# One piece's scan beside the end of the last piece, the preparation of the next and the later layers

## The chip, the cores and the metric

The kernel runs on one core of a Trainium2 chip. The metric is the device time of one execution in microseconds (us): the median of several runs. A core has five engines that run their own instruction lists and meet through semaphores: TensorE (PE in the profile, its weight loads PEld), VectorE (DVE), ScalarE (ACT), GpSimd (POOL) and SyncE (SP), which issues the DMAs.

## The reference

Eight images of 192 channels by 48 x 48 pass through four layers, all in fp32. Cut to what matters:

```python
# layer 0: projection, 3x3 depthwise convolution, selective scan over the 2304 tokens, norm, gate
xin, z = split(x_hwc @ in_proj_w.T)            # 192 -> 2 x 384
u      = silu(conv3x3(xin) + conv_b)
dt_low, B, C = split(u @ x_proj_w.T)           # 12, 16, 16
delta  = softplus(dt_low @ dt_proj_w.T + dt_proj_b)
h[t]   = exp(delta[t] * A) * h[t-1] + (delta[t] * u[t]) * B[t]   # 384 channels x 16 states
y      = sum over states of h[t] * C[t], + u * D_param
out    = (layer_norm(y) * ln_g + ln_b) * silu(z)
x      = x + instance_norm(fuse_w @ (out @ out_proj_w.T) + fuse_b)
# layer 1: pooled weights, masked depthwise 3x3 (four taps)
# layer 2: norm, 2-D Fourier transform, small MLP per frequency, inverse; then norm and MLP 192-768-192
# layer 3: norm, sedenion product over 4x4 windows, GELU, projection; then norm and MLP 192-768-192
```

## The kernel before

**Pieces.** Layer 0 goes over an image in six pieces of eight image rows, 384 tokens each, with 384 channels as three groups of 128 partitions. A piece has three steps. `prepare` (L427) makes the projection on PE, the convolution (nine taps, on DVE for two or three of the groups, on PE with diagonal weights for one of them where `conv_shared` says so), u, the 44 rows of dt, B and C, and delta = softplus as Abs, Exp and Ln on ACT with an add and a maximum on DVE; B and C go to a DRAM scratch. `scan` (L571) runs 24 steps n: two of the 16 states of one group of channels each. In a step ACT makes two exponentials (L604), DVE multiplies delta times u by B for both states (L614), runs two recurrences (`tensor_tensor_scan`, L631) and multiplies by C (L619), POOL keeps the last column as the state of the next piece (L644), and PE adds the two states into a PSUM bank through an identity matrix (L652). The rows of B and C come by DMA (L587), broadcast to 128 partitions, for three steps at a time. `finish` (L659) adds u times D, takes mean and variance over the channels with a matrix of ones, norms, gates by silu(z), projects and stores the result.

**Order by dues.** Every engine's program of a stage is a generator that yields *dues*, numbers from 0 to 1. `merged` (L47) sorts the instructions of several stages that run side by side by their dues into one list for each engine; the list is fixed when the program is built, and each engine runs its list in order, waiting at each semaphore. `together` (L172) makes one block of side-by-side stages, with a barrier of all engines at its end. `in_sequence` (L150) puts stages one after another inside a block, each with a share of the dues, with a drain and a barrier of the engines between two of them.

**Blocks.** `setup_and_layer_0` runs layer 0 of the first image alone, in eight blocks: the setup with prepare of piece 0, then for each piece its scan beside finish of the piece before and prepare of the piece after, then finish of the last. Here a second set of memory in the arena and two sets of three PSUM banks (`k.alone`) are used. Then a loop of seven turns (`later_layers`) has six blocks a turn. In block j the part of the later layers of image b that `CUTS` names runs beside piece j of layer 0 of image b + 1:

```python
side_by_side.append(k.in_sequence(
    piece, *(prepare(k, nxt, j, k.beside[j]), scan(k, nxt, j, k.beside[j]), finish(k, j, k.beside[j]))))
```

The three steps of a piece run one after another, with the shares of the dues in `SHARES[j][1]`; `SHARES[j][0]` has those of the later layers' stages. In the loop layer 0 has PSUM banks 5 to 7 and the later layers banks 0 to 4. After the loop the later layers of the last image run alone in six blocks.

**The later layers by block.** Block 1: instance norm and layer 1, the move to token-major, the row transforms, 2 of 13 frequency chunks. Block 2: 8 chunks. Block 3: 3 chunks, rows back, norm, 2 MLP chunks. Block 4: 4 MLP chunks, norm, the sedenion transform, products and transform back. Block 5: corrections. Block 6: projection, norm, 6 MLP chunks. A frequency chunk has steps of two matmuls with a GELU between them: PE fills one of three banks (L1186), ACT empties it (L1210), PE adds into one of two other banks (L1200), which DVE copies out at a chunk's end (L1217).

Of the kernel before, what the change touches and what calls it, by code (L numbers as in the profile page):

```python
# [128 lines left out]
class Core:  # L129
# [69 lines left out]
    def even(self):  # L199

        if self.parity:
# [7 lines left out]
             w2=[48, 4, C], b2=[96, 2, 4], fc1b=[128, 1], fc2v=[128, 2], fc2b=[1, 1],  # L209
             m1=[96, 2, FF], m1b=[128, NF], m2=[128, NF, C], rows=[96, 5, C], lnv=[96, 6, 2], signs=[96, 16, 16], f1=[96, 2, FF], f1b=[128, NF],  # L210
# [131 lines left out]
def setup_sedenion(k):  # L342
# [6 lines left out]
    prod = ar[0:96, 17920:18176].rearrange("p (k j) -> p k j", k=16)  # L349

    def sync(sp):
        yield 0
        sp.dma_start(ws, d["wsed"]).then_inc(loaded, 16)
        yield .4
        sp.wait_ge(w_ready, 1)
        sp.dma_start(d["w_minus"], ws2).then_inc(stored, 16)
        yield .95
        sp.wait_ge(w_ready, 2)
        sp.dma_start(d["w_hat"], ws).then_inc(stored, 16)
        yield 1  # L360
        sp.wait_ge(stored, 32)

    def vector(dve):
# [5 lines left out]
        for mo in range(2):  # L369
# [3 lines left out]
            link(nc.vector.tensor_tensor(prod, k.t["signs"][:], v, ALU.mult))  # L373
# [40 lines left out]
class PieceMemory:  # L414

    def __init__(self, loads_ahead, conv_shared, **parts):  # L420
        self.loads_ahead, self.conv_shared = loads_ahead, conv_shared
        self.x, self.u, self.delta, self.du, self.bc, self.banks = (parts[n] for n in ("x", "u", "delta", "du", "bc", "banks"))
        self.y, self.rstd, self.sz, self.tot, self.fo = (parts[n] for n in ("y", "rstd", "sz", "tot", "fo"))
        self.next = None


def prepare(k, b, j, mem):  # L427
# [38 lines left out]
    def tensor(pe):  # L466
        yield .02
        if mem.loads_ahead == 0 or j == 0:
            pe.wait_ge(loaded, 16)
        for m in range(ND):  # L470
            for kc in range(2):
                last = nc.tensor.matmul(bank[m][:, 0:n_tok], k.t["w_in"][:, kc, m * 128:m * 128 + 128],
                                        mem.x[:, kc, off:off + n_tok], start=kc == 0, stop=kc == 1)
            last.then_inc(in_mm, 1)

        for tap in range(9 if mem.conv_shared else 0):
            yield .12 + .3 * tap / 9
# [9 lines left out]
        yield .6  # L487
        for m in range(ND):
            pe.wait_ge(copied, m + 1)
            pe.wait_ge(u_done, min(ND, m + 1 + ND - n_dve))  # L490
            last = nc.tensor.matmul(bank[0][0:R + 2 * NS, 0:TT], k.t["w_xp"][:, m, :], mem.u[:, m, :],
                                    start=m == 0, stop=m == ND - 1)
        last.then_inc(xp_mm, 1)
        yield .65
        pe.wait_ge(xp_done, 1)
        for m in range(ND):
# [1238 lines left out]
```

## Time and profile before

| | |
|---|---|
| median of 3 runs | 10675.05 us (10657.68 to 10682.98) |
| profiled execution | 10669.16 us, its span 10667.4 us |
| layer 0 of the first image, 8 blocks | 0 to 875 us of the span |
| loop, 7 turns of 6 blocks | 875 to 9905 us |
| later layers of the last image, 6 blocks | 9905 to 10667 us |
| busy: PE, DVE, ACT, POOL | 7890 (74%), 7155 (67%), 4621 (43%), 909 (9%) us |
| mean granted TensorE clock | 0.858 |

Busy times are of whole instructions; matmuls are pipelined and their ends are modelled, so that PE may be busy without being at its peak. An fp32 matmul has two records. The granted clock has two levels, 1.2 and 2.4 GHz; 1.00 is the higher. The third turn of the loop (3457.6 to 4747.8 us) is taken as the example: its blocks end where SP clears the semaphores of the block before.

### The profile page before, as it was taken

Reading aid. Unit: us, or ns where it says so; the run is one execution under the profiler, and the core shown is the slowest. Engines: PE = TensorE matmul, PEld = TensorE weight load, DVE = VectorE, ACT = ScalarE, POOL = GpSimd, SP = SyncE. Lnnn points to the kernel's source line nnn. Section 1 sums busy time; section 2 is a strip of 40 time slices with the busy share of each in tenths; the row PEclk is TensorE's granted clock in tenths of the full one; section 3 lists DMA queues with packets and bytes.
Section 4 is the critical chain, followed back from the end, with each engine's and each line's share of the span. In section 5 each row is a group of like instructions: output and inputs, shape, how many; then the busy total and the mean of one; then the engine's idle time right before and its main releaser. Section 6 shows DMA issues by size and latency. Waiting matters only on the chain. (4 is left out here: it accounts for less than half of the span.)

```text
span 10667.4 us, 85212 instructions
## 1 busy us (share of the span) xinstructions
PE 7890.3 (74%) x29504; PEld 4989.2 (47%) x29504; DVE 7154.9 (67%) x10607; ACT 4620.8 (43%) x7285; POOL 909.2 (9%) x1262
## 2 busy tenths in 40 slices
PE   4665876858778587776778687786877868778678
PEld 2222445634456344553446444464445634456457
DVE  6997567766686776767666676667667775577232
ACT  2443643446424473245633455334643446434321
POOL 1110000100000010000100010000100100001000
PEclk6877988979889898888988889888998989879889
DMA  2112112121121111121111121112111121121110
GB/s 81 58 58 63 33 41 61 45 58 44 38 60 47 48 57 34 52 53 53 51 42 44 53 59 40 52 42 59 44 41 51 53 65 33 41 58 47 32 31 21
DMA packets 194902, 517.82 MB, mean 49 GB/s; under 512 B 15966, under 2 KB 74986, under 8 KB 188666
## 3 DMA queue, kind: packets, MB, share of 16 engines
q1 hardware_dynamic: 194458, 512.17, 17.6%
q8 instruction: 246, 4.03, 0.2%
q14 instruction: 198, 1.62, 0.1%
HBM read 434.25 MB, written 77.86 MB: 48 GB/s over the span
## 5 line engine op out<-in xcount | busy, mean ns | idle before, releaser
L652 PE MATMUL psum<-scan_work,ident 128*128 128x384 f32 x4608 | 2008.7, 564 | 1215.9 <-DVE scan_work L619 1213.9
L631 DVE TENSOR_TENSOR_SCAN scan_work<-decay,state,scan_work 128x384 f32<-128x384 f32 x2304 | 2211.3, 1001 | 1.8
L652 PEld LDWEIGHTS psum<-scan_work,ident 128*128 128x128 f32 x4608 | 894.9, 210 | 2108.0 <-DVE scan_work L619 1506.4
L604 ACT ACTIVATE decay<-delta,A 128x384 f32<-128x384 f32 x2160 | 1141.2, 603 | 710.5 <-DVE scan_work L631 637.6
L644 POOL COPY state<-scan_work 128x2 f32<-128x2 f32 x1152 | 879.2, 763 | 6551.7 <-DVE scan_work L631 6551.7
L614 DVE TENSOR_TENSOR scan_work<-delta_u,b_and_c 128x768 f32<-128x768 f32 x1080 | 1009.8, 935 | 430.7 <-DMA b_and_c<-bc_scratch 419.6
L619 DVE TENSOR_TENSOR scan_work<-scan_work,b_and_c 128x768 f32<-128x768 f32 x1152 | 1100.7, 955 | 82.1 <-POOL state L644 10.8
L1200 PE MATMUL psum<-arena,fc_idft 128*96 128x368 f32 (+1 forms) x2400 | 977.4, 491 | 129.2 <-ACT arena L1210 128.6
L1210 ACT ACTIVATE arena<-psum,fc1b 128x368 f32<-128x368 f32 (+1 forms) x1200 | 654.7, 566 | 792.6 <-PE psum L1186 766.7
L1186 PE MATMUL psum<-arena,dft_fc 96*128 96x368 f32 (+1 forms) x2400 | 969.4, 489 | 20.6 <-SPq L166 8.8
L1436 PE MATMUL psum<-arena 96*96 96x144 f32 x6016 | 819.5, 295 | 125.0 <-PEq L175 124.4
L1436 PEld LDWEIGHTS psum<-arena 96*96 96x96 f32 x6016 | 796.5, 170 | 205.3 <-issue 177.6
L1186 PEld LDWEIGHTS psum<-arena,dft_fc 96*128 96x128 f32 x2400 | 468.2, 197 | 375.9 <-issue 41.6
L1200 PEld LDWEIGHTS psum<-arena,fc_idft 128*96 128x96 f32 x2400 | 392.2, 167 | 503.8 <-ACT arena L1210 201.7
L1076 DVE TENSOR_TENSOR arena<-psum,arena 96x192 f32<-96x192 f32 x384 | 133.3, 347 | 616.2 <-PE psum L1050 616.1
L1037 PE MATMUL psum<-arena,m 96*128 96x384 f32 x1152 | 446.4, 543 | 47.4 <-DVEq L166 34.2
L548 DVE SCALAR_TENSOR_TENSOR u<-conv_in,conv_w,u 128x384 f32<-128x384 f32 x832 | 453.4, 606 | 0.1
L1037 PE MATMUL psum<-arena,f 96*128 96x384 f32 x1152 | 424.2, 514 | 32.7 <-DVEq L166 27.8
L604 ACT ACT_TABLE_LOAD x317 | 406.7, 1283 | 28.9 <-PEq L175 19.9
L1050 PE MATMUL psum<-m,arena 128*96 128x192 f32 x2304 | 402.7, 331 | 11.9 <-DVEq L166 11.9
L1050 PEld LDWEIGHTS psum<-m,arena 128*96 128x96 f32 x2304 | 380.9, 166 | 50.0 <-issue 21.2
L1050 PE MATMUL psum<-f,arena 128*96 128x192 f32 x2304 | 395.1, 326 | 8.7 <-DVE arena L1076 8.7
(200 smaller groups left out, 9222.5 us busy)
## 6 DMA issues: line engine op xcount, KB each, us to landing
b_and_c<-bc_scratch SPq DMA_DIRECT2D x384, 768.0 KB, 5.3
arena<-w_hat_scratch SPq DMA_DIRECT2D x8, 2304.0 KB, 12.9
arena<-w_minus_scratch SPq DMA_DIRECT2D x40, 432.0 KB, 4.1
arena<-fused_scratch SPq DMA_DIRECT2D x8, 1728.0 KB
arena<-in_x SPq DMA_DIRECT2D x8, 1728.0 KB
spec_in_scratch<-arena SPq DMA_DIRECT2D x48, 288.0 KB, 3.7
arena<-spec_out_scratch SPq DMA_DIRECT2D x16, 864.0 KB, 10.0
residual_scratch<-arena SPq DMA_DIRECT2D x8, 1728.0 KB, 7.8
```

The costliest lines, as they stand in the source:

```text
L604: nc.scalar.activation(k.a[:, n % (2 * ND), sub, :], mem.delta[:, m, :], ACT.Exp, scale=k.A[:, at:at + 1]).then_inc(decay, 1)
L614: nc.vector.tensor_tensor(k.hw[:, n % 3, :, :], mem.du[:, m, :].unsqueeze(1).to_broadcast([128, 2, TT]), k.bc[:, p % 2, 0, :, :], ALU.mult ...
L619: nc.vector.tensor_tensor(k.hw[:, n % 3, :, :], k.hw[:, n % 3, :, :], k.bc[:, (n // ND) % 2, 1, :, :], ALU.mult).then_inc(times_c, 1)
L631: nc.vector.tensor_tensor_scan(k.hw[:, n % 3, sub, :], k.a[:, n % (2 * ND), sub, :], k.hw[:, n % 3, sub, :], k.state[:, at:at + 1], ALU.mu ...
L644: nc.gpsimd.tensor_copy(k.state[:, m * NS + 2 * p:m * NS + 2 * p + 2], k.hw[:, n % 3, :, TT - 1]).then_inc(kept, 1)
L652: last = nc.tensor.matmul(mem.banks[m][:, 0:TT], k.t["ident"][:], k.hw[:, n % 3, sub, :], start=p == 0 and sub == 0, stop=p == NS // 2 - 1 ...
L1037: last = nc.tensor.matmul(k.P[:, n % 3, 0:Q], t[w1][:, kc, m * 128:m * 128 + 128], src[:, kc, 4 * (begin + j):4 * (begin + j) + 4, :].rear ...
L1050: last = nc.tensor.matmul(k.P[0:96, 3 + n % 2, 0:C], k.hid[:, j % 2, m, w * 96:w * 96 + 96], t[w2][:, m, :], start=m == 0, stop=m == NF - 1)
L1186: nc.tensor.matmul(k.P[:, n % 3, 0:cols], k.G[:, s, g * 128:g * 128 + 128], k.Rb[:, c0:c0 + cols], start=True, stop=True).then_inc(hid_mm, 1)
L1200: nc.tensor.matmul(k.P[0:96, 3 + j % 2, 0:cols], k.V[:, s, g, :], k.fh[:, n % NB, 0:cols], start=(s == 0 and g == 0), stop=(s == ns - 1 an ...
L1210: nc.scalar.activation(k.fh[:, n % NB, 0:cols], k.P[:, n % 3, 0:cols], ACT.Gelu, bias=k.t["fc1b"][:, 0:1]).then_inc(gel, 1)
L1436: last = nc.tensor.matmul(k.P[0:96, n % 5, q * NW:q * NW + NW], k.wsed[:, kc, i ^ kk, mo * 96:mo * 96 + 96], k.cw[:, kc, i, :], start=m == ...
```

## The change

In the loop block j holds the scan of piece j beside finish of piece j - 1, then prepare of piece j + 1, and the later layers as before. In the first block piece 0 is prepared first (15% of the dues), then its scan runs beside prepare of piece 1. In the last block the scan of piece 5 runs beside finish of piece 4 (80%), and finish of piece 5 follows (19%). In blocks 2 to 5 finish has 45% of the dues and prepare 50%, and the scan's 24 steps are spread over the whole block.

- Memory: three pieces' x, and two sets of u, delta and delta times u stand outside the arena; the ring of decay factors is four steps deep instead of six; y, the gates and rstd have memory of their own; w2 and the sign table are loaded when needed.
- PSUM: the scan has banks 5 to 7; prepare and finish have bank 4 alone in the loop (banks 0 to 2 in the setup) and use it again and again, each fill behind the emptying of the last; the later layers have banks 0 to 3, so that their rings go from five to four banks, the MLP's first from three to two, and the frequency sums from two to one.
- The convolution of one group of channels is on PE in every piece (before: in pieces 0, 2, 3 and 5 of the loop).
- softplus: the maximum is a Relu on ACT into delta-u's place, instead of an add of the bias on DVE.
- finish: mean and variance add the three groups in PSUM, instead of two adds on DVE before each matmul; y is made at the scan's end.
- The end of a block loads B and C of the next scan's first steps and makes the exponentials of its first two steps, as a scan before starts with these. The x of the next piece is loaded a block ahead.

```diff
+    def beside(self, *stages):
+
+        def program(name):
+            return lambda eng: merged([st[name](eng) for st in stages if name in st])
...
+    CONV, XP, DT = ND, ND + 1, ND + 2
+    emptied = [(copied, m + 1) for m in range(ND)] + [(u_done, 1), (xp_done, 1)] + [(soft, 2 * m + 2) for m in range(ND)]
+
+    def bank(use):
+        return work[use % len(work)]
+
+    def bank_free(pe, use):
+        if use >= len(work):
+            pe.wait_ge(*emptied[use - len(work)])
...
+            dt = bank(DT + m)[:, 0:TT]
+            nc.scalar.activation(piece.delta[:, m, :], dt, ACT.Abs, bias=v[:, DT_B, m:m + 1]).then_inc(soft, 1)
+            nc.scalar.activation(piece.du[:, m, :], dt, ACT.Relu, bias=v[:, DT_B, m:m + 1]).then_inc(soft, 1)
...
-        for m in range(ND):
-            yield .7 + .02 * m
-            dve.wait_ge(soft, m + 1)
-            nc.vector.tensor_scalar(mem.du[:, m, :], dt_bank[m][:, 0:TT], v[:, DT_B, m:m + 1], None, ALU.add).then_inc(delta, 1)
...
+        if following is not None:
+            yield .985
+            sp.wait_ge(following.bc_out, 16)
+            sp.wait_ge(times_c, N - ND)
+            bc_load(sp, following, 0, bc_next)
+            yield 1
+            sp.wait_ge(bc_next, 16)
...
-            if g >= 2 * ND:
-                act.wait_ge(scanned, 2 * (g + DG - 2 * ND))
+            if g >= DEEP:
+                act.wait_ge(scanned, 2 * (g + DG - DEEP))
...
+        if following is not None:
+            yield .99
+            act.wait_ge(following.delta_done, 1)
+            act.wait_ge(scanned, 2 * (N - DEEP + AHEAD))
+            for n in range(AHEAD):
+                exponential(following, n, decay_next)
...
+        for m in range(ND):
+            last = nc.tensor.matmul(bank(MEAN)[:, 0:TT], k.ones[:], y[:, m, :], start=m == 0, stop=m == ND - 1)
+        last.then_inc(mean_mm, 1)
...
+        for m in range(ND):
+            yield .4 + .05 * m
+            bank_free(pe, Z + m)
...
-                if n >= 3:
-                    pe.wait_ge(act_done, n - 2)
+                if n >= 2:
+                    pe.wait_ge(act_done, n - 1)
...
-            if j >= 2 and s == 0 and g == 0:
-                pe.wait_ge(got, j - 1)
-            nc.tensor.matmul(k.P[0:96, 3 + j % 2, 0:cols], k.V[:, s, g, :], k.fh[:, n % NB, 0:cols],
+            if j >= 1 and s == 0 and g == 0:
+                pe.wait_ge(got, j)
+            nc.tensor.matmul(k.P[0:96, 3, 0:cols], k.V[:, s, g, :], k.fh[:, n % NB, 0:cols],
...
-SHARES = (((9.6, 23.3, 4.0, 17.5, 45.6, 0.0), (6.9, 29.1, 45.4, 15.2, 3.4)),
-          ((3.6, 96.4, 0.0), (1.1, 24.3, 47.2, 26.5, 0.9)),
-          ((1.9, 56.5, 13.6, 8.8, 8.5, 10.7), (0.0, 15.9, 47.9, 25.9, 10.3)),
-          ((1.0, 52.2, 5.2, 8.3, 26.0, 7.3), (1.6, 21.1, 39.5, 21.6, 16.2)),
-          ((2.3, 97.7, 0.0), (4.5, 29.7, 48.6, 17.2, 0.0)),
-          ((0.0, 24.0, 10.4, 65.6, 0.0), (2.2, 32.9, 39.6, 22.3, 2.9)))
+SHARES = (((9.6, 23.3, 4.0, 17.5, 45.6, 0.0), (15, 82, 3)),
+          ((3.6, 96.4, 0.0), ()),
+          ((1.9, 56.5, 13.6, 8.8, 8.5, 10.7), ()),
+          ((1.0, 52.2, 5.2, 8.3, 26.0, 7.3), ()),
+          ((2.3, 97.7, 0.0), ()),
+          ((0.0, 24.0, 10.4, 65.6, 0.0), (80, 19, 1)))
...
+    if j == 0:
+        first, = k.sems(1)
+        start, then = prepare(k, piece, work, first), prepare(k, k.pieces[1], work, loaded)
+        return [fetch(k, nxt, piece, first), load,
+                k.in_sequence((0,) + shares[:2] + (shares[2],), start,
+                              k.beside(scan(k, piece, None, k.pieces[1]), k.in_sequence((0, 95, 5), then)))]
+    ended = finish(k, k.pieces[j - 1], work)
+    if j + 1 < NT:
+        coming = prepare(k, k.pieces[j + 1], work, loaded)
+        return [load, scan(k, piece, k.pieces[j - 1], k.pieces[j + 1], begun=True), k.in_sequence((0, 45, 50, 5), ended, coming)]
+    main = scan(k, piece, k.pieces[j - 1], None, begun=True)
+    return [k.in_sequence((0,) + shares[:2] + (shares[2],), k.beside(main, ended), finish(k, piece, work))]
...
-            side_by_side.append(k.in_sequence(
-                piece, *(prepare(k, nxt, j, k.beside[j]), scan(k, nxt, j, k.beside[j]), finish(k, j, k.beside[j]))))
+            side_by_side += piece_streams(k, nxt, j, piece, [k.P[:, 4, :]])
```

## Rows read from the trace of the kernel before

**Rows 1.** Windows, blocks 1 to 6: us; PE, PEld, DVE, ACT, POOL busy; clock, DMA.
```profile
3457.60:3687.40 229.80, 124.56 (x355) 63.85 (x356) 171.65 (x251) 103.68 (x151) 17.98 (x31) 0.77 0.25 64
3687.40:3887.70 200.30, 179.15 (x533) 95.90 (x534) 121.47 (x153) 134.74 (x203) 18.38 (x26) 0.96 0.14 41
3887.70:4110.30 222.60, 158.72 (x503) 88.87 (x503) 148.46 (x253) 107.16 (x157) 19.65 (x26) 0.87 0.15 42
4110.30:4357.60 247.30, 171.78 (x631) 111.80 (x631) 176.49 (x246) 86.15 (x150) 14.74 (x26) 0.81 0.20 55
4357.60:4533.70 176.10, 153.69 (x901) 124.92 (x901) 122.97 (x157) 47.23 (x79) 19.55 (x26) 0.94 0.14 40
4533.70:4747.80 214.10, 185.10 (x742) 129.31 (x742) 147.97 (x261) 108.07 (x180) 20.76 (x29) 0.91 0.18 48
```

**Rows 2.** Windows: scan stretch of block 2, and the sum over all six.
```profile
3732.60:3839.40 106.80, 93.39 (x277) 50.37 (x276) 89.61 (x100) 77.11 (x115) 17.97 (x24) 0.95 0.21 62
...
sum 665.10, PE 498.66 PEld 301.17 DVE 589.87 ACT 330.55 POOL 107.76; mean PE 83.11 PEld 50.20 DVE 98.31 ACT 55.09 POOL 17.96
```

**Rows 3.** Waits, whole span: waiter, awaited, us in total, times, longest.
```profile
DVE scan_work L614 <- DMA b_and_c<-bc_scratch: 447.7, 48, 18.7
```

**Rows 4.** Windows, later layers alone, by stages in order of time.
```profile
9904.90:9980.20 75.30, 9.95 (x68) 9.58 (x68) 41.01 (x79) 19.45 (x22) 0.37 (x2) 0.52 0.21 47
9980.20:10010.70 30.50, 14.44 (x24) 5.77 (x24) 18.21 (x34) 5.88 (x13) 0.00 (x0) 0.61 0.29 73
10010.70:10044.80 34.10, 33.19 (x97) 18.28 (x98) 1.07 (x2) 14.78 (x25) 0.00 (x0) 0.91 0.26 42
10044.80:10165.00 120.20, 119.30 (x385) 67.33 (x386) 4.29 (x8) 54.43 (x96) 0.00 (x0) 1.00 0.04 10
10203.30:10237.50 34.20, 11.40 (x24) 5.17 (x24) 16.22 (x61) 1.31 (x2) 0.00 (x0) 0.62 0.31 59
10237.50:10250.40 12.90, 8.35 (x48) 7.37 (x48) 12.41 (x29) 6.12 (x13) 0.00 (x0) 0.50 0.00 1
10286.20:10349.90 63.70, 62.34 (x288) 49.20 (x288) 12.77 (x48) 15.20 (x25) 0.00 (x0) 1.00 0.00 1
10371.00:10391.50 20.50, 0.00 (x0) 0.00 (x0) 20.39 (x16) 0.00 (x0) 0.00 (x0) 0.50 0.52 116
10391.50:10430.80 39.30, 18.16 (x129) 17.95 (x130) 20.39 (x16) 5.80 (x12) 0.00 (x0) 0.72 0.23 60
10430.80:10526.80 96.00, 95.22 (x752) 94.97 (x752) 6.64 (x12) 0.16 (x1) 0.00 (x0) 0.97 0.00 1
10526.80:10555.00 28.20, 19.41 (x96) 16.37 (x96) 16.60 (x72) 12.71 (x35) 0.00 (x0) 0.84 0.28 64
10567.60:10667.40 99.80, 96.31 (x432) 75.35 (x432) 8.51 (x25) 22.17 (x37) 0.00 (x0) 0.97 0.06 18
```

**Rows 5.** Windows, layer 0 alone: a scan block, and the last finish.
```profile
374.80:496.80 122.00, 73.94 (x166) 33.85 (x166) 111.02 (x136) 51.70 (x83) 22.35 (x25) 0.83 0.20 57
848.10:875.40 27.30, 12.74 (x28) 5.84 (x28) 10.88 (x17) 8.99 (x14) 0.23 (x2) 0.75 0.04 11
```

**Rows 6.** Lines, kept apart by shape: operands, count, busy us, mean ns, idle before.
```profile
L552 DVE TENSOR_SCALAR delta_u<-psum,vec 128x384 f32<-128x384 f32 x135 | 80.9, 614 | 275.2 <-ACT delta L526 274.4
```

**Rows 7.** Windows: block 1 before its scan; block 6 after its scan.
```profile
3457.60:3534.10 76.50, 27.70 (x102) 16.86 (x102) 47.22 (x69) 29.59 (x34) 0.66 (x6) 0.63 0.22 52
...
4704.90:4747.80 42.90, 36.74 (x173) 28.52 (x171) 14.10 (x27) 15.91 (x23) 0.26 (x3) 0.99 0.09 28
```

**Rows 8.** Timeline in block 2: start, us, what, [idle before]; ACT, then PE.
```profile
3781.64 1.28 ACT L604 ACT_TABLE_LOAD   x1
3782.93 2.13 ACT L604 ACTIVATE decay<-delta,A 128x384 f32<-128x384 f32 x4
3785.08 1.28 ACT L1210 ACT_TABLE_LOAD   x1
...
3787.00 0.86 PE L1200 MATMUL psum<-arena,fc_idft 128*96 128x368 f32 x2 [0.97 <-ACT arena L1210]
```

**Rows 9.** Page, costliest groups: the table loads ahead of the scan's exponentials.
```profile
L604 ACT ACT_TABLE_LOAD x317 | 406.7, 1283 | 28.9 <-PEq L175 19.9
```

More of the change, by code:

```diff
@@ L487, in tensor @@
         yield .6
-        for m in range(ND):
[L489 to L495, printed above, removed]
-        for m in range(ND):
-            nc.tensor.matmul(dt_bank[m][:, 0:TT], k.t["w_dt"][:, m * 128:m * 128 + 128], k.xp[0:R, :],
+        for n, m in enumerate((ND - 1, *range(n_dve))):
+            pe.wait_ge(u_done, n + 1)
+            if n == 0:
+                bank_free(pe, XP)
+            last = nc.tensor.matmul(bank(XP)[0:R + 2 * NS, 0:TT], k.t["w_xp"][:, m, :], piece.u[:, m, :],
+                                    start=n == 0, stop=n == ND - 1)
+        last.then_inc(xp_mm, 1)
+        for m in range(ND):
+            yield .66 + .04 * m
+            if m == 0:
+                pe.wait_ge(xp_done, 1)
+            bank_free(pe, DT + m)
+            nc.tensor.matmul(bank(DT + m)[:, 0:TT], k.t["w_dt"][:, m * 128:m * 128 + 128], k.xp[0:R, :],
                              start=True, stop=True).then_inc(dt_mm, 1)
@@ L637, in vector @@
             outputs(n)
+        for m in range(ND):
+            yield (N + .6 + .3 * m) / END
+            dve.wait_ge(summed, N - ND + m + 1)
+            if m == 0 and before is not None:
+                dve.wait_ge(before.out_mm, 2)
+            nc.vector.scalar_tensor_tensor(k.y[:, m, :], piece.u[:, m, :], v[:, D_PAR, m:m + 1], piece.acc[m][:, 0:TT],
+                                           ALU.mult, ALU.add).then_inc(y_done, 1)
     def gpsimd(pool):
@@ L651, in tensor @@
             for sub in range(2):
-                last = nc.tensor.matmul(mem.banks[m][:, 0:TT], k.t["ident"][:], k.hw[:, n % 3, sub, :],
+                last = nc.tensor.matmul(piece.acc[m][:, 0:TT], k.t["ident"][:], k.hw[:, n % 3, sub, :],
                                         start=p == 0 and sub == 0, stop=p == NS // 2 - 1 and sub == 1)
@@ L702, in tensor @@
[L702 to L725 removed]
+            dve.wait_ge(z_done, m + 1)
@@ L727, in scalar @@
+            nc.vector.tensor_tensor(y[:, m, :], y[:, m, :], sz[:, m, :], ALU.mult).then_inc(gate, 1)
     def scalar(act):
         for m in range(ND):
-            yield .06 + .02 * m
+            yield .15 + .03 * m
+            act.wait_ge(cent, m + 1)
+            nc.scalar.activation(sz[:, m, :], y[:, m, :], ACT.Square).then_inc(sq, 1)
+        yield .38
+        act.wait_ge(var_mm, 1)
+        nc.scalar.activation(rs, bank(VAR)[:, 0:TT], ACT.Sqrt, bias=k.eps[:]).then_inc(root, 1)
+        for m in range(ND):
+            yield .45 + .05 * m
@@ L746, in scalar @@
             act.wait_ge(out_mm, mo + 1)
-            nc.scalar.activation(fo[:, mo, :], mem.banks[(2, 0)[mo]][0:96, 0:TT], ACT.Identity,
+            if mo == 0:
+                act.wait_ge(gate, ND)
+            nc.scalar.activation(fo[:, mo, :], bank(OUT + mo)[0:96, 0:TT], ACT.Identity,
                                  bias=k.t["vec192"][:, 0, mo:mo + 1]).then_inc(out, 1)
```

410 lines of the change are left out of this document (203 added, 207 removed).

## The prediction

> **What bounds the kernel now.** I read the windows of one turn of the loop first. Its six blocks take 229.8, 200.3, 222.6, 247.3, 176.1 and 214.1 us, together 1290.2, and the loop runs seven times. In no block is an engine full: DVE is busy 889 of 1290 us, PE 973 [rows 1]. The reader should then split each block at its scan. The six scan stretches take 665.1 us, with DVE busy in 590 of them; outside them DVE works only 889 - 590 = 299 of 625 us [rows 1, 2]. So DVE carries the scan stretches, and the rest is the chains of prepare and finish with the later layers beside them. A scan also starts late: DVE waits 447.7 us for the first B and C rows of 48 pieces, 9.3 us each [rows 3]. PE is no free resource either. With the later layers alone the eight frequency chunks take 120.2 us and PE is busy in 119.3 of them at granted clock 1.00, the full 2.4 GHz; the corrections take 96.0 with 95.2 [rows 4].
>
> **The loads of a piece.** In the scan stretch of the second block DVE is busy 89.6 us over 100 instructions; less four copies of some 0.54 that is 87.6, or 3.65 us for each of 24 steps [rows 2]. A finish is 10.9 us of DVE in 17 instructions, and a block of scan, finish and prepare without later layers 111.0 [rows 5], which leaves 111.0 - 87.6 - 10.9 = 12.5 for prepare. On PE one record of 368 columns takes 119.3/385 = 0.31 us back to back at full clock, so 0.324 for 384 columns [rows 4]. A scan step has 4 records, 1.3 us.
>
> **What is removed and added.** Prepare gives its three bias adds (0.61 us each [rows 6]) to ACT as Relu: -1.8 on DVE, and about +1.8 on ACT, taking the same width at the same price. Finish gives four adds to two accumulating matmuls: -2.3 on DVE, +1.3 on PE. Two of six pieces move nine convolution taps from DVE to PE: -5.5 and 18 x 0.324 = +5.8 us. A piece then has 87.6 + 8.6 + 10.7 = 107 us of DVE and 31 + 10.4 + 13.6 = 55 us of PE. These savings are some 36 us of DVE a turn; they are not the change's size. The w2 load and the earlier x load lie beside other transfers and cost nothing unless the queue blocks: SP is in order, so a late B and C row would cost DVE up to 9.3 us [rows 3].
>
> **What is moved.** Each engine runs one list, ordered by due. Where engines meet, none can run past the other, so I take each stage of the later layers with the share of scan steps that its dues now hold (26 steps' worth over the block, 24 real), and charge the slower engine. Where one engine alone is full I divide by 0.95; where two are near full by 0.87 to 0.93. In the second block's scan stretch now, DVE and PE are both close: 89.6 busy, and (277 - 92) x 0.31 + 92 x 0.324 = 87 of 106.8, 0.82 to 0.84, lead-in included [rows 2].
>
> Block 1. Piece 0 is still prepared first. The stretch that now holds prepare, the norm and the move to tokens takes 76.5 us [rows 7]; 7 steps come into it, 25.5 us: 102. Row transforms: DVE 18.2 + 20.4 + 5 of convolution = 43.7, so 46. Two frequency chunks: PE 33.2 + 15 + 4 = 52, so 55. Tail 5, for the next piece's first B and C rows, which now load at a block's end (between 0 and 9.3 [rows 3]; taken in the middle, as SP may reach that load early). **208**, now 229.8.
> Block 2. PE 119.3 + 31.2 + 10.4 + 13.6 = 174.5. ACT feeds the same matmuls, so 0.87: 201. The frequency sums keep one PSUM bank of two: at seven or eight chunk ends PE waits for DVE's 0.54 us copy, 0.8 with the handing over: +6. **207**, now 200.3: no gain.
> Block 3. Three chunks with 15 steps: DVE 69, PE 70, so 78. Rows back: DVE 16.2 + 13 + 7 = 36, chain 34.2, so 40. Norm 12.4 + 8.4, so 23. Two MLP chunks, half of 62.3 on PE, with transposed remnants 34 + 5, so 41. End and tail 13. **195**, now 222.6.
> Block 4. Four MLP chunks with 13.6 steps: PE 62.3 + 17.8 + 13 = 93, so 100. Norm about 12.5 + 8, with its store 25. Transform 20.4 + 8 + 4.5, so 35. Products: 20.4 + 25 + 5 of DVE behind the chain of its matmuls, 58. End and tail 8. **226**, now 247.3.
> Block 5. PE 95.2 + 55.2 = 150.4, at 0.92 with the tail 165. **165**, now 176.1.
> Block 6. Project 16.6 + 28.6 + 1.6 = 47, so 49; norm 27, so 29; the MLP to 80% of the dues 67 + 25 of PE = 92, so 99; finish of piece 5 beside the rest 43, as its stretch of 42.9 has now [rows 7]; 2 at the end. **222**, now 214.1: the steps that lay beside PE's long MLP now lie beside project and norm, where DVE is the slower.
> (The stage loads are those of the later layers alone [rows 4].)
>
> Sum 1223 against 1290.2: -67 a turn, -470 in seven. Layer 0 alone: DVE 107 of now 111 in 122 us [rows 5]; four blocks at 116, the next 3 less and the first 2: -27. The last image alone: twelve chunk ends at 0.8, +10. The profiled execution has a span of 10667.4 in 10669.2 us, 6 under the median of 10675.05. 10667 - 470 - 27 + 10 + 2 = **10182, say 10180 us**.
>
> **Where a rule speaks against it.** Prepare and finish have 13 uses of PSUM a piece, and their banks go from three to one in the loop. With one, TensorE waits till ACT or DVE has emptied it, and the later layers' matmuls queue behind that wait. The shortest is one ACT instruction, 0.53 us (2.13 for four); the longest lies behind a group of exponentials between two table loads, 1.28 + 2.13 + 1.28 = 4.7. Now, with three banks for the frequencies, such a group costs PE 0.97 us [rows 8]. Eleven of the 13 are handings over: 11 x 0.5 to 11 x 4.7 = 6 to 52 us a piece on PE. I take the part that is late near the lower end, about 10 in blocks where PE is late (it is in the factors 0.87 to 0.93), since the dues put each fill behind its emptying and DVE-bound stretches hide it. The Trainium skill (Perfetto Trace Analysis, Optimizing Tensor Performance) wants independent matmul groups to rotate through different banks so that emptying one overlaps the next; by it this change would lose what it gains, which is the first rival.
>
> The second price is ACT's. 317 table loads stand before exponentials [rows 9], of at most 12 groups x 48 = 576; spread over the block, nearly every group may need one, and the later layers one back: up to 2 x 259 x 1.283 = 665 us of ACT. The exponentials start 0.01 us after the load's end [rows 8], so I price a switch at 1.28. The Trainium skill (ScalarE: Activation LUTs, What ACT_TABLE_LOAD costs) gives 1283 ns and 1380 ns of drain, 2.66 in all; by that the same switches would be 1380 us. The row shows no such gap.
>
> **Rivals.**
> Slower: the single bank. If each of 11 handings over waits half a group of exponentials, 2.5 us, in the four blocks of six where PE is late at least half the time, a turn gains 110: 1223 + 110 = 1333, 7 x 43 = +300, about 10,970 us. It decides from 67/44 = 1.5 us a handing over. For: in-order PE, ACT busy 134.7 of 200.3 in block 2 [rows 1]. Against: ACT has 47 of 176 in block 5, and three of six blocks have DVE late for long. Chance 0.15, of it 0.03 within the bound of no change.
> Small gain: table loads. If half of the 665 us of ACT falls on PE's path, 10,180 + 330 = 10,510. Chance 0.15.
> Large gain: engines run ahead of each other over stage borders, so every stage reaches 0.97 and the tails vanish: some 1135 a turn, -1090 in all, 9580. Against: DVE reaches 89.6 of 106.8 in a stretch that is its own [rows 2]. Anything under 9850: 0.12.
> That it doesn't overlap as it says (scan steps bunched at a block's end behind prepare's waits) would leave the blocks at their present lengths, about 10,670, and lies within the chance of no change.
> The forecast, 9850 to 10,480, keeps 0.58.
>
> **The numbers.** A measurement here can tell about 0.2%, 21 us, from no change. Range 9750 to 10,640: the forecast's own, all of the table loads and the upper end of the large gain, 0.8 in all; the single bank lies above. Faster 0.58 + 0.15 + 0.12 = 0.85, same 0.03, slower 0.12.
>
> **What would show it.** Blocks of a turn near 208, 207, 195, 226, 165, 222: the first, third and fourth shorter by 20 to 30, the second and sixth no shorter. DVE's wait for B and C rows falls from 448 us to that of the eight first pieces, 75. DVE's busy time in a turn falls from 889 to about 853 us, its share rises from 69 to 70%. Table loads before exponentials rise from 317 towards 576. Wrong it is if PE's waits for ACT at the lines of prepare and finish come to over 1.5 us each, if block 6 shortens (then engines do run ahead over stage borders), or if DVE stays under 65%.

## The result, and the profile after

The changed kernel takes **10485.54 us** (median of 3 runs, 10481.66 to 10490.58) against 10675.05: a ratio of **0.9826**, 95% interval 0.9803 to 0.9848, or 190 us less. The direction was as forecast and the time lies in the range, but the forecast was 10,180: 190 us came of 495. The interval is clear of no change.

The windows of the six blocks of the same turn come first; they answer [rows 1] and have its columns (us; PE, PEld, DVE, ACT, POOL busy; clock; DMA).

```profile
3371.60:3621.30 249.70, 150.99 (x369) 75.70 (x370) 172.64 (x255) 112.13 (x164) 25.24 (x30) 0.72 0.24 61
3621.30:3822.20 200.90, 186.52 (x559) 100.87 (x560) 111.53 (x138) 136.89 (x207) 19.42 (x25) 0.97 0.14 41
3822.20:4027.10 204.90, 157.33 (x511) 89.76 (x511) 143.83 (x247) 105.58 (x160) 15.05 (x25) 0.89 0.17 46
4027.10:4257.70 230.60, 167.75 (x639) 110.10 (x639) 171.98 (x240) 90.49 (x156) 34.69 (x25) 0.81 0.21 59
4257.70:4410.60 152.90, 150.60 (x927) 123.29 (x928) 113.51 (x142) 52.63 (x85) 23.73 (x26) 1.00 0.15 46
4410.60:4644.00 233.40, 190.12 (x744) 131.41 (x744) 138.74 (x244) 110.37 (x178) 16.63 (x28) 0.92 0.15 42
sum 1272.40, PE 1003.31 PEld 631.13 DVE 852.23 ACT 608.09 POOL 134.75; mean PE 167.22 PEld 105.19 DVE 142.04 ACT 101.35 POOL 22.46
```

The removed work is gone as planned: DVE's 889 us of a turn are now 852 [rows 1]. Yet the turn is only 18 us shorter. Block 1 has become 20 us *longer*, and so has block 6; block 5 runs at clock 1.00 with PE busy in 150.6 of 152.9 us. The same over all blocks, in us, means of the seven turns:

| | block 1 | 2 | 3 | 4 | 5 | 6 | turn | layer 0 alone | last image |
|---|---|---|---|---|---|---|---|---|---|
| before | 230.6 | 200.5 | 221.7 | 247.1 | 176.5 | 213.6 | 1289.9 | 874.5 | 762.5 |
| forecast | 208 | 207 | 195 | 226 | 165 | 222 | 1223 | 847.5 (-27) | 772.5 (+10) |
| after | 247.9 | 200.8 | 205.8 | 230.5 | 153.2 | 233.2 | 1271.5 | 821.8 | 765.5 |
| after less forecast | +40 | -6 | +11 | +4.5 | -12 | +11 | +48.5 | -26 | -7 |

Seven turns of +48.5 are 340; less 26 and 7 that is 307, and by 306 us the forecast was too low (10,180 against 10,485.5). So the miss lies in the turns. Block 1 alone has 40 of the 48.5 us; blocks 3, 4 and 6 have 26.5, and blocks 2 and 5 take 18 back.

Then the waits of the whole span (waiter, awaited, us in total, times, longest). The first line answers [rows 3].

```profile
DVE scan_work L658 <- DMA b_and_c<-bc_scratch: 53.0, 15, 6.5
DVE bn_parts L837 <- DMA arena<-in_x: 207.7, 8, 27.5
...
PE psum L704 <- DVE scan_work L663: 1017.1, 348, 9.9
PE psum L1253 <- ACT arena L1263: 172.0, 106, 4.1
PE psum L1090 <- ACT arena L1121: 77.9, 55, 3.2
PE psum L520 <- ACT delta_u L550: 36.7, 28, 2.1
PE psum L743 <- ACT scan_rstd L783: 32.0, 28, 2.8
PE psum L743 <- ACT gates L787: 31.3, 34, 2.5
```

DVE's 448 us of waiting for B and C rows have become 53. A new wait has appeared, for the instance norm's load of x: 207.7 us in eight times. One of them, 27.5, is in the last image, where the kernel before had it too (once, 21.6); the other seven, some 26 us each, are new, one in each turn. L1253 and L1090 are the matmuls of the frequencies and of the MLP, which wait for GELU; L520 and L743 are handings over of the one bank in prepare and finish, 1.3, 1.1 and 0.9 us each time that PE waits. With all lines of these waits added, DVE waits 2549 us for PE where it was 1562, and PE 1171 for DVE where it was 1640: the bound has moved towards PE.

### The profile page after: what moved, and what is told of

Same layout as the page of the kernel before. It is cut to its first block and busy times, and to the rows that moved or that the text cites. A ratio compares the mean times of both kernels' runs of the same rounds, so it can differ in the third digit from the quotient of the medians.

```text
span 10488.5 us, 86078 instructions
## 1 busy us (share of the span) xinstructions
PE 8082.1 (77%) x30140; PEld 5085.3 (48%) x30140; DVE 6877.1 (66%) x10145; ACT 4768.0 (45%) x7480; POOL 1085.1 (10%) x1262
## 5 line engine op out<-in xcount | busy, mean ns | idle before, releaser
L704 PEld LDWEIGHTS psum<-scan_work,ident 128*128 128x128 f32 x4608 | 944.7, 217 | 1851.3 <-DVE scan_work L663 1214.9
L696 POOL COPY state<-scan_work 128x2 f32<-128x2 f32 x1152 | 1038.2, 901 | 7533.1 <-DVE scan_work L676 7508.2
L619 ACT ACTIVATE decay<-delta,A 128x384 f32<-128x384 f32 x2304 | 1226.5, 603 | 1163.4 <-DVE scan_work L676 629.2
L658 DVE TENSOR_TENSOR scan_work<-delta_u,b_and_c 128x768 f32<-128x768 f32 x1152 | 1082.5, 940 | 193.1 <-PE psum L704 77.9
L1253 PE MATMUL psum<-arena,fc_idft 128*96 128x368 f32 (+1 forms) x2400 | 977.5, 491 | 173.7 <-ACT arena L1263 172.0
L1489 PEld LDWEIGHTS psum<-arena 96*96 96x96 f32 x6016 | 760.5, 163 | 115.2 <-issue 78.6
L1489 PE MATMUL psum<-arena 96*96 96x144 f32 x6016 | 790.3, 287 | 21.7 <-PEq L183 21.1
L1253 PEld LDWEIGHTS psum<-arena,fc_idft 128*96 128x96 f32 x2400 | 389.2, 167 | 552.7 <-ACT arena L1263 263.8
L1270 DVE COPY arena<-psum 96x368 f32<-96x368 f32 (+1 forms) x104 | 56.0, 538 | 839.1 <-PE psum L1253 839.1
L503 PE MATMUL psum<-conv_in,conv_diagonals 128*128 128x384 f32 x864 | 403.6, 577 | 139.2 <-DVEq L166 68.7
L491 PE MATMUL psum<-x_piece,w_in 96*128 96x384 f32 (+2 forms) x576 | 276.9, 614 | 254.9 <-DVEq L166 156.9
L1090 PE MATMUL psum<-arena,f 96*128 96x384 f32 x1152 | 425.2, 520 | 49.7 <-ACT arena L1121 46.0
L1371 DVE TENSOR_TENSOR arena<-arena 96x1152 f32<-96x1152 f32 x256 | 333.3, 1346 | 154.7 <-ACT arena L1448 99.9
```

The lines of the kernel that those rows point to most:

```text
L619: nc.scalar.activation(k.a[:, n % DEEP, sub, :], of.delta[:, m, :], ACT.Exp, scale=k.A[:, at:at + 1]).then_inc(sem, 1)
L658: nc.vector.tensor_tensor(k.hw[:, n % 3, :, :], piece.du[:, m, :].unsqueeze(1).to_broadcast([128, 2, TT]), k.bc[:, p % 2, 0, :, :], ALU.mu ...
L696: nc.gpsimd.tensor_copy(k.state[:, m * NS + 2 * p:m * NS + 2 * p + 2], k.hw[:, n % 3, :, TT - 1]).then_inc(kept, 1)
L704: last = nc.tensor.matmul(piece.acc[m][:, 0:TT], k.t["ident"][:], k.hw[:, n % 3, sub, :], start=p == 0 and sub == 0, stop=p == NS // 2 - 1 ...
L1090: last = nc.tensor.matmul(k.P[:, n % 2, 0:Q], t[w1][:, kc, m * 128:m * 128 + 128], src[:, kc, 4 * (begin + j):4 * (begin + j) + 4, :].rear ...
L1253: nc.tensor.matmul(k.P[0:96, 3, 0:cols], k.V[:, s, g, :], k.fh[:, n % NB, 0:cols], start=(s == 0 and g == 0), stop=(s == ns - 1 and g == G ...
```

## The experiments

Each is an edit of the changed kernel, unless said; differences "from after" are against its 10485.54 us. The kernel before had medians of 10,661 to 10,675 beside all of them, so a difference from after of less than some 14 us may be none.

**The single bank (e4).** Layer 0 alone, which still has three banks, is given one.

```diff
-    work = [k.P[:, n, :] for n in range(3)]
+    work = [k.P[:, n, :] for n in range(1)]
```

> In the setup, where layer 0 runs alone, finish and prepare have one PSUM bank instead of three, as in the loop. Theory (handing a bank over costs PE about one ACT instruction, and DVE is what is late): the scan blocks stay at 110 to 113 us, the time at 10,486 to 10,500. Rival (each of 11 handings over costs 2.5 us on the path): the blocks go to about 138, the time up by 135, to 10,620.

One run, 10489.98: +4, which can't be told from none. Layer 0 alone takes 836.6 us. That is 15 more than after's 821.8, but the traces of e1, e2, e5, e7, e9 and e11, whose layer 0 alone is unchanged, have 823 to 831 there, so one bank cost 6 to 15 us in that part, 1 to 3 a piece, where the rival had 27. In layer 0 alone DVE is the late engine. For the loop, where PE is late too, the evidence is block 5 (one bank, clock 1.00, 12 us shorter than forecast) and the three waits of about 1 us each above. With these the first rival falls: 1.5 us a handing over was needed on PE's path, in four blocks of six.

**The lead-in (e3).** A scan no longer asks for the next piece's first B and C rows and first exponentials at its end, nor does it find them begun.

```diff
-        return [load, scan(k, piece, k.pieces[j - 1], k.pieces[j + 1], begun=True), k.in_sequence((0, 45, 50, 5), ended, coming)]
-    main = scan(k, piece, k.pieces[j - 1], None, begun=True)
+        return [load, scan(k, piece, k.pieces[j - 1]), k.in_sequence((0, 45, 50, 5), ended, coming)]
+    main = scan(k, piece, k.pieces[j - 1])
```

(And likewise for the first piece and in layer 0 alone.)

> One part is undone: no scan loads the next scan's first B and C rows or makes its first exponentials; each scan begins with its own load. Theory (the lead-in of 9.3 us, less the tail at a block's end, is on the path): layer 0 alone goes from 111 to about 118 us a block, blocks 2 to 6 of a turn lengthen by 4 to 9 us each; 40 blocks at about 7: 10,486 to about 10,765 (10,650 to 10,860). Rival (beside the later layers the lead-in is covered, since DVE is seldom late): the five blocks of layer 0 alone lengthen by 7 each, those of the loop by under 2: 10,500 to 10,570.

10719.08 (10705.10 to 10720.91), ratio to before 1.0045 (1.0029 to 1.0062): +233 from after, as expected. The wait of [rows 3] is back, in its waits:

```profile
DVE scan_work L658 <- DMA b_and_c<-bc_scratch: 387.2, 55, 15.5
```

So this one part is worth 233 us, more than the whole change gains. Without it, scanning beside prepare and finish loses slightly, 45 us.

**SP's list (e1).** In block 1 the store of B and C of the piece being prepared is due at 9.0% of the block, the instance norm's loads at 9.6%. SP issues in that order, and the store waits for x_proj. SP's timeline from the start of block 1, before, then after (start, us, what):

```profile
3457.81 0.36 SPq L567 DMA_DIRECT2D x_piece<-in_x  x1
3458.23 1.60 SPq L771 DMA_DIRECT2D arena<-fused_scratch  x1
3460.02 0.34 SPq L772 DMA_DIRECT2D arena<-in_x  x1
```

```profile
3371.75 1.96 SPq L587 DMA_DIRECT2D x_piece<-in_x  x2
3399.50 0.33 SPq L466 DMA_DIRECT2D bc_scratch<-x_proj  x1
3399.88 0.41 SPq L822 DMA_DIRECT2D arena<-fused_scratch  x1
...
3400.94 0.34 SPq L824 DMA_DIRECT2D arena<-in_x  x1
```

The loads leave 28 us into the block instead of 0.6, behind L466. The experiment puts that store behind them and does nothing else.

```diff
-def prepare(k, piece, work, loaded):
+def prepare(k, piece, work, loaded, store=.6):
...
-        yield .6
+        yield store
         sp.wait_ge(xp_done, 1)
...
-        start, then = prepare(k, piece, work, first), prepare(k, k.pieces[1], work, loaded)
+        start, then = prepare(k, piece, work, first, store=.65), prepare(k, k.pieces[1], work, loaded)
```

> One due is changed: in block 1 of a turn the store of piece 0's B and C (which waits for x_proj) comes behind the loads of fused and x of the instance norm in SP's list, at 9.75% instead of 9.0%; the loads are at 9.6%. Theory (SP's order took the gain of block 1): the loads are issued some 2 us into the block instead of 28, DVE's wait for them falls from 26.7 us to under 8, block 1 falls from 248 to about 222, and the time from 10,486 to about 10,305 (10,270 to 10,360). Rival (the wait is covered: prepare's chain or DVE's scan steps set the block's length anyway): block 1 shortens by less than 8 us, 10,430 to 10,490.

10390.98 (10382.67 to 10397.79), ratio to before 0.9741 (0.9724 to 0.9757): **-95**, about half of what was expected, and between the ranges of theory and rival. Its SP timeline, its norm wait, and the window of block 1 up to the end of the move to tokens:

```profile
3339.02 0.44 SPq L822 DMA_DIRECT2D arena<-fused_scratch  x1
...
3340.11 0.34 SPq L824 DMA_DIRECT2D arena<-in_x  x1
3363.47 0.31 SPq L466 DMA_DIRECT2D bc_scratch<-x_proj  x1
```

```profile
DVE bn_parts L837 <- DMA arena<-in_x: 41.3, 8, 26.9
```

```profile
3336.90:3453.00 116.10, 58.14 (x154) 29.82 (x154) 81.89 (x134) 45.78 (x64) 11.00 (x14) 0.63 0.26 66
```

The wait is nearly gone from the turns, some 2 us each are left (the 26.9 is that of the last image): 166 us less of it, and 95 of time. Block 1 went from 247.9 to 234.8: DVE's idle time was filled only in part. Prepare's chain is still there: in e1 DVE waits 10.0 us in that stretch for softplus on ACT, where after had no such wait.

**Dues of blocks 1, 6 and 4 (e7, e2, e5).** The shares say how much of a block's dues each stage of the later layers holds (and, second, each part of layer 0). e7 gives prepare of the first piece 30% of block 1 where it had 15; e2 takes dues from project and norm in block 6 and gives them to the MLP; e5 gives dues to the MLP in block 4.

```diff
-SHARES = (((9.6, 23.3, 4.0, 17.5, 45.6, 0.0), (15, 82, 3)),
+SHARES = (((9.6, 23.3, 4.0, 17.5, 45.6, 0.0), (30, 67, 3)),
```

```diff
-          ((0.0, 24.0, 10.4, 65.6, 0.0), (80, 19, 1)))
+          ((0.0, 14.0, 6.0, 80.0, 0.0), (80, 19, 1)))
```

```diff
-          ((1.0, 52.2, 5.2, 8.3, 26.0, 7.3), ()),
+          ((1.0, 64.0, 4.0, 6.0, 19.0, 6.0), ()),
```

> In block 1 prepare of piece 0 has 30% of the dues instead of 15, and its scan with prepare of piece 1 has 67 instead of 82. The loads of the instance norm, at 9.6%, then come ahead of prepare's store (18%), and most of the norm (9.6 to 32.9%) lies beside prepare's chain instead of behind it. Theory (block 1 lost its gain since prepare's chain of 40 us now runs with nothing of the later layers beside it): prepare and norm end at about 70 us, the rest as scan and stages in about 145: block 1 falls from 248 to about 215, the time from 10,486 to about 10,255 (10,200 to 10,330), below the run in which the loads alone came first (10,391). Rival (only SP's order mattered): no better than that run, 10,370 to 10,420.

> In block 6 the dues of the later layers' stages are changed alone: project 14 instead of 24, norm 6 instead of 10.4, MLP 80 instead of 65.6, so that 6.5 scan steps instead of 11 lie beside project and norm and 17.5 beside the MLP. Theory (a stage costs its slower engine, and no engine runs past a stage's border): project and norm fall from 77 us to about 60, the MLP up to the scan's end from 113 to 111, then finish of piece 5 beside the rest about 42: block 6 falls from 233 to about 213, the time from 10,486 to about 10,345 (10,310 to 10,400). Rival (engines make up for it across stages, or PE's total load sets the block): block 6 stays at 228 to 238, 10,450 to 10,520.

> In block 4 the dues of the later layers' stages are changed alone: MLP 64 instead of 52.2, norm 4 for 5.2, transform 6 for 8.3, products 19 for 26, so that some 17 scan steps instead of 14 lie beside the MLP, where PE is the slower, and fewer beside norm, transform and products, where DVE is. Theory (a stage costs its slower engine): the MLP stage stays near its 103 us, the stages after it fall from 127 to about 110, block 4 from 230.5 to about 213, the time from 10,486 to about 10,365 (10,320 to 10,410). Rival (DVE's total of some 180 us and the chain set the block, wherever the steps lie): 226 to 233 us, 10,455 to 10,500.

e7: 10352.46 (10344.52 to 10366.18), ratio to before 0.9706 (0.9690 to 0.9722), -133, between the ranges of its theory and its rival; block 1 is 231.4. The later due of that store also puts the loads first, so e7 contains e1, and in block 1 itself it is only 3 us better; block 2 is another 2.6 us shorter than in e1.
e2: 10390.79 (10386.23 to 10391.85), 0.9739 (0.9723 to 0.9756), **-95**, in the range of its theory; block 6 is 219.1, under the 222 of the forecast.
e5: 10513.84 (10510.19 to 10515.86), 0.9856 (0.9839 to 0.9872), **+28** where a gain of 120 was expected, and over the rival's range too. Windows say why, of the two parts of block 4 (the MLP's; the rest), after and then e5:

```profile
4027.10:4129.90 102.80, 97.68 (x376) 68.08 (x377) 64.52 (x110) 51.90 (x78) 7.43 (x14) 0.95 0.14 44
4129.90:4257.70 127.80, 70.06 (x264) 42.02 (x262) 107.46 (x131) 38.59 (x78) 27.26 (x11) 0.71 0.26 71
```

```profile
4024.60:4139.70 115.10, 108.08 (x408) 73.24 (x408) 78.59 (x128) 57.31 (x88) 7.38 (x17) 0.95 0.15 46
4139.70:4259.70 120.00, 53.31 (x232) 34.22 (x231) 93.84 (x114) 34.48 (x71) 23.40 (x8) 0.68 0.26 69
```

DVE had 38 of 102.8 us free in the MLP's part, but PE had 5. Moving dues moves the whole stream of layer 0 with them, not the scan alone: of 32 more records 12 are three scan steps and 20 are prepare's projection and convolution (L491, L503). These 10.4 us more on PE make that part 12.3 longer, and the rest gets only 7.8 shorter, though DVE has 13.6 us less to do in it; that chains of waits hold its length is read from this and not tried. In block 6 the same step pays: in e2 the MLP's part to the end of the scan grows from 109.6 to 121.4, but project and norm, where DVE is the slower, fall from 81.0 to 63.3, and what comes after the scan from 42.8 to 34.7:

```profile
4410.60:4463.40 52.80, 35.82 (x134) 25.24 (x134) 46.05 (x107) 32.19 (x60) 2.79 (x8) 0.87 0.30 79
4463.40:4491.60 28.20, 17.70 (x71) 10.84 (x71) 26.75 (x46) 14.42 (x25) 2.73 (x4) 0.77 0.09 28
4491.60:4601.20 109.60, 101.06 (x387) 69.85 (x388) 56.18 (x75) 51.09 (x73) 10.80 (x12) 0.95 0.12 34
```

```profile
4379.90:4423.30 43.40, 28.68 (x118) 20.88 (x118) 35.34 (x95) 26.27 (x52) 1.57 (x5) 0.88 0.29 78
4423.30:4443.20 19.90, 12.47 (x57) 8.87 (x57) 19.45 (x38) 9.96 (x20) 1.49 (x2) 0.66 0.12 40
4443.20:4564.60 121.40, 118.93 (x457) 82.58 (x458) 74.84 (x96) 65.92 (x93) 14.68 (x17) 0.96 0.14 39
```

Above are the windows of block 6, after and then e2: project, norm, and the MLP to the scan's end.

**Table loads (e9, e10, e12).** Replacing GELU by Relu in the three places of the later layers takes away most of what those layers switch tables for. It makes another output, and serves only to price the loads. e9 does so in the changed kernel, e10 in the kernel before.

```diff
-            nc.scalar.activation(k.fh[:, n % NB, 0:cols], k.P[:, n % 3, 0:cols], ACT.Gelu,
+            nc.scalar.activation(k.fh[:, n % NB, 0:cols], k.P[:, n % 3, 0:cols], ACT.Relu,
```

> All GELUs of the later layers are replaced by Relu, which needs no table load of its own, so the output is another; 232 + 100 + 29 table loads ahead of GELUs and most of 365 ahead of exponentials go. Theory (behind a group of exponentials between two loads PE waits for ACT, and this is what keeps the stages with GELUs at 0.81 to 0.87 of PE's load): blocks 2 and 6 shorten by 10 to 20 us each, 1, 3 and 4 by 5 to 10, block 5 not: 10,485 to 10,100-10,250. Rival (the loads lie off the path, PE and DVE wait for each other): less than 4 us a block, over 10,370.

> The same replacement of GELU by Relu in the kernel before. Theory (the change put more of ACT's loads on PE's path): the kernel before gains less by it than the changed one, under 150 us, 10,525 to 10,640. Rival (the loads cost both the same): it gains as much as the changed kernel, within 60 us.

e9: 10063.29 in one run, **-422** from after, more than its theory had; its turn is 61.6 shorter. e10: 10592.78 in one run, **-72** from 10665.19 on that chip, as its theory had it; its turn is 12.2 shorter. One Relu takes as long as one GELU (0.565 and 0.567 us in the frequencies). Loads fell from 1070 to 489 and from 1019 to 340; the largest groups, of after and then e9:

```profile
L619 ACT ACT_TABLE_LOAD x365 | 468.3, 1283 | 19.1 <-DVE scan_work L676 9.0 <-PEq L183 3.1
L1263 ACT ACT_TABLE_LOAD x232 | 297.7, 1283 | 34.7 <-PE psum L1239 30.8
```

```profile
L619 ACT ACT_TABLE_LOAD x204 | 261.7, 1283 | 16.3 <-DVE scan_work L676 9.0 <-PEq L183 3.1
```

A load taken away gives back 422/581 = 0.73 us in the changed kernel and 72/679 = 0.11 in the one before. So the change hardly adds loads (1019 to 1070, 5%), but it takes away what covered them. In the waits of e9 PE no longer waits for ACT at L1253 at all, where it was 172.0 us, and at L1090 this is left of 77.9:

```profile
PE psum L1090 <- ACT arena L1121: 2.8, 5, 0.7
```

In e9, PE's waits for ACT in all lines are 187 us for after's 482, and DVE's for PE 2184 for 2549; PE is busy in 178.2 of block 2's 181.5 us, at clock 1.00 for 0.97. The windows of e9's block 2 and the sum of its turn:

```profile
3483.60:3665.10 181.50, 178.18 (x559) 98.35 (x558) 111.36 (x138) 102.34 (x181) 19.45 (x25) 1.00 0.17 45
...
sum 1211.70, PE 981.99 PEld 625.61 DVE 851.86 ACT 499.30 POOL 125.26; mean PE 163.67 PEld 104.27 DVE 141.98 ACT 83.22 POOL 20.88
```

So not all of the 61.6 us a turn are waits: PE is also busy 21 us less (982.0 for 1003.3) with the same number of records, where in e10 it is 4 us less than in the kernel before. That kernel had a like wait of PE for the same GELU, and it cost little:

```profile
PE psum L1200 <- ACT arena L1210: 128.6, 87, 4.3
```

In e10 PE's waits for ACT fall by 113 us (432 to 319), in e9 by 295. That DVE, which set the pace before, covered the loads there is read from these waits and not tried by itself.

e12 makes the exponentials in groups of three steps instead of two, for fewer switches, with a decay ring of six steps. To make room, finish's y and rstd lie in the place of u and delta, so it is not the group's size alone that changes.

```diff
-AHEAD = 2
+AHEAD = 3
...
-    DG = 2
+    DG = 3
```

> The exponentials are made for three scan steps at a time instead of two, with a ring of six steps' decay factors instead of four; y and rstd lie in u's and delta's place to make room. Eight groups a piece instead of twelve, so a third of the table loads ahead of exponentials (365) and ahead of GELUs goes. Theory (the price of the loads goes with their number; it was 62 us a turn): -20 a turn, -140 in all, about 10,345 (10,300 to 10,400). Rival (PE waits for what a group takes beyond its slack of two matmul steps, some 2.2 us; a group takes 1.28 + 6 x 0.53 + 1.28 = 5.8 instead of 4.7, so 8 x 3.6 = 29 for 12 x 2.5 = 30 us): no change, 10,450 to 10,500.

10473.56 (10467.83 to 10484.49), ratio 0.9821 (0.9804 to 0.9837): -12, which is hardly clear of none, with 894 loads. 176 fewer loads would have been 129 us at 0.73. The time is the rival's. Blocks 2 and 6 are longer by 4.6 and 8.6 us, while 1, 3 and 4 are shorter by 4 to 6. A longer group keeps ACT from GELU for longer: in the third turn PE's waits for GELU grow from 10.7 to 14.3 us in block 2 and from 6.0 to 10.7 in block 6. What y and rstd have to do with it was not tried apart.

**Both dues (e11), and with groups of three (e13).** e11 has the edits of e7 and e2; e13 has those and e12's.

> The two changes of dues that helped are made together: 30 and 67 for 15 and 82 in block 1, and 14, 6, 80 for 24, 10.4, 65.6 in block 6. Theory (they act on different blocks, and add): 10,486 - 133 - 95, about 10,257 (10,230 to 10,300). Rival (a block's end carries over into the next, so that one takes back part of the other): 10,300 to 10,350.

> Groups of three and both changes of dues. Theory: 10,257 - 140, about 10,120 (10,060 to 10,200). Rival (groups of three change nothing): 10,240 to 10,290.

e11: **10257.64** (10243.07 to 10267.82), ratio to before 0.9615 (0.9599 to 0.9631): 228 under after, the sum of its two parts (133 + 95), and faster than both kernels. e13: 10302.85 (10300.02 to 10305.18), 0.9661 (0.9645 to 0.9678): 45 slower than e11, above its theory and its rival. Here too blocks 2 and 6 are the longer ones, by 5.0 and 9.6 us.

## Why the prediction was right or wrong

The direction was right, and so were the instructions removed. But the gain that came is no more than that of the lead-in (e3); the rest of what scanning beside prepare and finish was to give was lost again, by two steps of the sum that failed. Block 1's first term, 102 us, measured 131.6: its window was misread, and the sum had nothing for a change in the order of DMA issue. And in blocks 1, 3, 4 and 6 the factors and margins left too little for ACT's table loads: without the GELUs' switches (e9) these four are 12, 13, 7 and 11 us shorter. That the time lies in the range is owed to the table-load rival, for which the range was widened: the forecast's own part of it ended at 10,480.

**The instructions removed and moved: right.** DVE's turn is 852.2 us for a forecast 853. (Its share of the turn is 67% and not 70, because the turn is longer than forecast.) The wait for B and C rows fell to 53 (forecast 75). Exponentials' loads rose from 317 to 365, well short of 576. Of the blocks that were to shorten by 20 to 30 us, 3 and 4 shortened by 16 and 17, and block 1 lengthened by 17.

**The lead-in: right, and more than the whole gain.** e3 prices it at 233 us; the gain is 190.

**Layer 0 alone and block 5: the gain was mis-sized, too small.** A scan block alone, which answers [rows 5], is 111.6 for 122.0, where the sum said 116 (its terms, four blocks of 6, 3 and 2, make -29, not -27):

```profile
365.40:477.00 111.60, 74.16 (x175) 35.17 (x176) 107.29 (x130) 52.10 (x85) 24.44 (x25) 0.86 0.20 63
```

DVE is busy in 107.3 of it (the sum had 107), so it needed 4 us of slack where the sum left 9. Block 5 had 150.4 us of PE at a factor of 0.92, and a tail; it has 150.6 us of PE and runs at 150.6/152.9 = 0.985. What the factor held there for waits on one bank isn't seen. The Trainium skill's rule on rotating banks (Perfetto Trace Analysis, Optimizing Tensor Performance), which the prediction weighed, would have cost this change its gain; here the runs show little of it: 6 to 15 us of e4's layer 0 alone, and nothing in its total that they can tell. The frequency sums' single bank was priced at 0.8 us a chunk end; with the last image alone the block with eight chunks takes 122.3 for 120.2 us, so about 0.3 each.

**Block 1: the step that failed.** Its first term, "76.5 us [rows 7]; 7 steps come into it, 25.5 us: 102", took that stretch's loads as they stood before. Seven steps did come into it, but it measured 131.6, row transforms 47.8 (forecast 46), and the frequencies to the end 70.3 (55 + 5):

```profile
3371.60:3503.20 131.60, 59.65 (x154) 31.44 (x154) 81.85 (x134) 45.67 (x64) 10.93 (x13) 0.63 0.23 58
3503.20:3551.00 47.80, 31.94 (x59) 14.39 (x59) 43.74 (x68) 15.59 (x28) 4.49 (x6) 0.71 0.27 73
3551.00:3621.30 70.30, 59.40 (x157) 29.88 (x158) 47.04 (x54) 50.87 (x72) 9.82 (x12) 0.88 0.24 59
```

Of the 30 us in the first stretch 15.5 are SP's order (in e1 it takes 116.1). The prediction named SP's order, but only for B and C rows: it did not list which waiting DMAs now stand ahead of which loads. The 10 us of the frequencies are table loads: with Relu that part takes 59.5 and the block is 12 shorter. In the timeline, softplus' exponential and logarithm come between GELUs, each with its load, and PE waits 4.06 us:

```profile
3593.72 1.28 ACT L1263 ACT_TABLE_LOAD   x1
...
3595.60 1.28 ACT L553 ACT_TABLE_LOAD   x1
...
3596.90 1.16 ACT L553 ACTIVATE delta<-delta 128x1152 f32<-128x1152 f32 x1
...
3598.08 1.28 ACT L555 ACT_TABLE_LOAD   x1
...
3600.55 1.28 ACT L1263 ACT_TABLE_LOAD   x1
...
3602.47 1.54 PE L1253 MATMUL psum<-arena,fc_idft 128*96 128x368 f32 x2 [4.06 <-ACT arena L1263]
```

The other 14 us (116.1 in e1 for 102) come mostly from a misreading of [rows 7]. Its 76.5 us were taken to hold prepare, the norm and the move to tokens. But that window ends where prepare ends, with 8 of the move's 24 statistics done, and in the trace of the kernel before the last of the 24 starts 92.3 us into the block. After's first stretch holds all 24. Here are the statistics in the window 3457.6 to 3534.1 of the kernel before, then in 3371.6 to 3503.2 of after, then the last one in the timeline of the kernel before:

```profile
L913 DVE BATCH_NORM_STATS2 bn_parts<-arena 96x6 f32<-96x192 f32 x8 | 2.6, 326 | 0.0
```

```profile
L966 DVE BATCH_NORM_STATS2 bn_parts<-arena 96x6 f32<-96x192 f32 x24 | 7.9, 329 | 0.5 <-ACT arena L951 0.5
```

```profile
3549.87 0.32 DVE L913 BATCH_NORM_STATS2 bn_parts<-arena 96x6 f32<-96x192 f32 x1
```

DVE is busy in 81.9 us of e1's first stretch, where the term had 47.2 [rows 7] and 25.5: 9 us were left out, the rest of the statistics with their aggregates and the first six convolution taps of piece 1 above all. The last 5 us are waiting and were not traced further.

**Table loads: the rival, and its size.** The prediction put their price into factors of 0.87 to 0.95 and gave the rest to a rival of 10,510, "half of the 665 us of ACT falls on PE's path", with a chance of 0.15. That is nearest to the result, and its mechanism is there: 422 us hang on the switches of the later layers, of which 72 were there before, so 350 are new to a kernel in which PE is late more often (single runs). But the rival's reason, more loads, is not: there are 51 more, not up to 518. And the loads are not the whole of the miss, though 49 us a turn (61.6 - 12.2) is its size: taken by blocks, forecast and e9 agree within 2.5 us in 3, 4 and 6 (192.5, 224.0, 222.0), while block 1 is 28 longer and blocks 2 and 5 are 24 and 12 shorter than forecast. Block 1's cost and the shares that were too cautious in 2 and 5 cancel there.

**Block 6: mechanism right, size off.** It was to lengthen by 8 and lengthened by 20, by the stated cause (steps beside project and norm, where DVE is the slower); its term for these two, 49 + 29 = 78, measured 81.0, and its MLP and finish, 99 + 43, measured 109.6 + 42.8. The MLP's term is 10.6 us short, and with Relu the block is 11 shorter.

**Engines running ahead of each other over stage borders: not seen.** The large gain that rested on it didn't come, and e5 and e2 agree with stages that meet: work that is moved costs what the busier engine of its new stage pays for it.

## What to carry to other kernels

Where engines run lists in order, list for each queue, DMA issue too, what is moved ahead of what: a store that waits for compute held a load for 28 us and cost 95 us in seven turns. Once a change moves the bound to another engine, price again what was cheap before: taking away a table load gave 0.11 us in one kernel and 0.73 in the other, with about a thousand loads in each. Before a window's length goes into a sum, see by its counts that the work which it is to hold is in it. Before moving work into a stage where one engine idles, look at the other: the stage grows by the busier engine's part (12.3 us where PE had 5 free).

## What was not expected of the hardware

- A logarithm behind an exponential had a load of its own in each of the 48 pieces; in the timeline above it follows directly. From the groups of instructions of the changed kernel (count | busy us, mean ns | idle before):

```profile
L555 ACT ACT_TABLE_LOAD x48 | 61.6, 1283 | 0.9
```

- A switch cost no more than its load: in the same timeline the exponential at 3596.90 starts 0.02 us after the end of the load, as in [rows 8]. The 2.66 us of the Trainium skill (ScalarE: Activation LUTs, What ACT_TABLE_LOAD costs) is not seen here. That 51 more loads go with 350 us more is put down above to who waits for them.
- With one PSUM bank for all uses of prepare and finish, PE is busy in 0.985 of block 5, at clock 1.00, the full 2.4 GHz; the kernel before, with three, had 0.87 and 0.94 there [rows 1].
